# Joining products of a CNN-attention block cut into 32x64 pieces with idle products beside them, and the last pair's output products split around its variance

**Trace summary.** The page is one execution under the profiler, slowest core; times in us unless marked ns, Lnnn a source line. Parts: engine busy times, 40 slices in busy tenths (PEclk is TensorE's granted clock), DMA queues, the critical chain, the costliest instruction groups (busy, mean ns, idle before and its releaser), DMA issues.

```text
span 76.0 us, 1773 instructions; the slowest of 8 cores (74.1 to 76.0 us)
## 1 busy us (share of the span) xinstructions
PE 66.4 (87%) x746; PEld 40.4 (53%) x746; DVE 37.2 (49%) x100; ACT 44.9 (59%) x77; POOL 6.8 (9%) x16
## 2 busy tenths in 40 slices
PE   4997999999698967998999999999898899979640
PEld 4864589555296734754667256434333332668410
DVE  4500045926559340450996200660998995655130
ACT  6000699048695396447783743644979897346940
POOL 7100940750000000000000000000000000000000
PEclk9999999999999999999999999999999999999999
DMA  0979989100000000000000000000000000000002
GB/s 10 100 221 290 318 269 327 62 0 0 0 0 0 13 0 0 0 0 0 0 0 4 0 9 0 0 9 0 0 0 0 0 0 9 0 0 0 9 0 78
DMA packets 1256, 3.28 MB, mean 43 GB/s; under 512 B 272, under 2 KB 528, under 8 KB 1248
## 3 DMA queue, kind: packets, MB, share of 16 engines
q1 hardware_dynamic: 1248, 3.16, 15.0%
HBM read 3.02 MB, written 0.15 MB: 42 GB/s over the span
## 4 chain that ended last, share of the span: by engine, by line
PE 63%; ACT 16%; DVE 7%; DMA 7%; issue 3%; ACTq 1%; SPq 0%; DVEq 0%
PE ps L488 7%; DMA pack_x_sb<-pack_x 7%; PE ps L341 5%; PE ps L479 5%; PE ps L579 4%; PE ps L297 4%; PE ps L518 3%; PE ps L442 3%; PE ps L301 3%; PE ps L503 3%; ACT dt L732 3%; PE ps L497 2%; PE ps L395 2%; PE ps L326 2%; PE ps L469 2%
## 5 line engine op out<-in xcount | busy, mean ns | idle before, releaser
L297 PE MATMUL ps<-idle 128*128 128x128 f32 x50 | 8.2, 311 | 1.0 <-DVE idle L792 1.0
L297 PEld LDWEIGHTS ps<-idle 128*128 128x128 f32 x50 | 7.5, 219 | 1.5 <-DVE idle L792 1.0
L488 PE MATMUL ps<-x_tok,pack_d_sb 64*64 64x288 f32 x96 | 7.0, 412 | 0.1
L341 PE MATMUL ps<-xa,pack_q_sb 128*32 128x288 f32 x48 | 6.4, 406 | 0.0
L341 PE MATMUL ps<-xb,pack_q_sb 128*32 128x288 f32 x48 | 6.4, 407 | 0.0
L950 DVE SCALAR_TENSOR_TENSOR yb<-xc,pack_c_sb,zs 128x576 f32<-128x576 f32 x4 | 3.2, 813 | 5.9 <-ACT xc L724 5.9
L488 PEld LDWEIGHTS ps<-x_tok,pack_d_sb 64*64 64x64 f32 x96 | 3.2, 132 | 3.5 <-issue 2.2
L724 ACT ACTIVATE xc<-ps,pack_c_sb 128x576 f32<-128x576 f32 x4 | 3.0, 742 | 3.3 <-PE ps L488 3.3
L301 PE MATMUL ps<-sq,mean 128*128 128x288 f32 x12 | 3.8, 427 | 0.8 <-ACT sq L700 0.6
L649 ACT ACTIVATE sq<-ps 128x288 f32<-128x288 f32 x2 | 0.8, 412 | 5.8 <-PE ps L317 5.8
L732 ACT ACTIVATE dt<-ps,pack_c_sb 128x576 f32<-128x576 f32 x4 | 2.7, 738 | 2.5 <-PE ps L503 2.5
(11 more groups left out here) (194 smaller groups left out, 139.2 us busy)
## 6 DMA issues: line engine op xcount, KB each, us to landing
pack_r_sb<-pack_r SPq DMA_DIRECT2D x1, 966.5 KB, 9.3
pack_d_sb<-pack_d SPq DMA_DIRECT2D x1, 544.0 KB, 10.6
pack_q_sb<-pack_q SPq DMA_DIRECT2D x1, 408.0 KB, 6.5
pack_c_sb<-pack_c SPq DMA_DIRECT2D x1, 373.5 KB, 11.1
pack_b_sb<-pack_b SPq DMA_DIRECT2D x1, 330.0 KB, 5.9
pack_x_sb<-pack_x SPq DMA_DIRECT2D x1, 288.0 KB, 5.2
out<-fin SPq DMA_DIRECT2D x2, 72.0 KB, 1.6
pack_a_sb<-pack_a SPq DMA_DIRECT2D x1, 34.5 KB, 1.8
```

Source lines behind the costliest of these rows:

```text
L297: mm(ps[:, b, 0:P], idle[:], idle[:], start=True, stop=True)
L341: last = mm(bank(CONV_BANK[g], HALF, slice(C * t, C * (t + 1))), weights[:, k, a], (xb if a else xa)[:, HH * c + k:HH * (c + 1) + k, 0:G], ...
L488: last = mm(bank(2 * SLOT[d] + kind, HALF, part_rows(h)), w_conv[rows, k, block], window(d, k)[rows], start=(begins and k == 0), stop=(k = ...
```

**Timings so far.**

| what | value |
|---|---|
| time, median of 3 runs | 77.47 us (77.42 to 78.05) |
| profiled execution, its own time | 77.76 us |
| its span on the slowest core (5) | 76.0 us (other cores 74.1 to 75.4) |
| granted TensorE clock, mean of each core | 0.988 to 1.000 |
| busy share of the span | PE 87%, ACT 59%, DVE 49%, POOL 9% |
| chain that ended last, by engine | PE 63%, ACT 16%, DVE 7%, DMA 7%, issue 3% |
| tail on VectorE: product of the first pair with its deviations, then two additions | starts 64.17, takes 0.76; the additions 0.46 each, to 65.99 us |
| the `dt` products of direction 3 on VectorE (L984) | 62.46 to 63.29 us |

**Reference program.**

```python
# first block, its middle
x_cnn = sp_ia * x_cnn
x = jnp.concatenate([x_cnn, attn], axis=1)
x = gelu(conv1x1(x, cat_w, cat_b))
y = x + inp
x = conv1x1(ln2d(y, n2_g, n2_b), f1_w, f1_b)
...
# second block: four directions, then layer norm and an MLP
y = dt * jnp.sum(Bs * Cs, axis=-1, keepdims=True) + xc * D
y = y * jax.nn.silu(z)
y = _ln(y, nrm_g, nrm_b)
y = y @ out_w
...
agg = (o1 + flip(o2) + flip(o3) + flip(o4)) / 4.0
x = agg + shortcut
h = _ln(x, ln2_g, ln2_b)
h = gelu(h @ w1 + b1) @ w2 + b2
return h + shortcut
```

**Modification.**

`joined` multiplied 128x128 weights by 288 columns, once for each c. It now multiplies only the blocks that are not zero: four pieces of 32 rows by 64 outputs, each in its own part of the TensorE array. The `cm` part goes in two halves of 144 columns, each waiting for its own half of `cm`. One idle product stands after the `vs` part and four after the `cm` part.

In the tail, the output products of the second pair are taken apart: the part from `yb` is issued ahead of the pair's variance and the part from `dt` behind it. The outputs of the first pair move behind the centring of direction 3 and behind the wait for the first deviations. `centre(2, yb)` no longer waits for `dt`. The PSUM banks of the outputs, of the last layer norm, of the hidden layer and of the last product are exchanged accordingly.

```diff
--- before.py
+++ after.py
@@ -223,13 +223,13 @@
         SLOT = (0, 2, 3, 1)
         STATE_SLOTS, STEP_SLOTS, SUM_SLOTS, CENTRE_SLOTS = (0, 3), ((2, 0), (1, 0)), ((2, 0), (2, 3)), (2, 1, 2, 0)
 
-        VARL_BANKS, OUT_BANKS = ((2, 3), (4, 5)), ((6, 7), (2, 3))
+        VARL_BANKS, OUT_BANKS = ((2, 3), (4, 5)), ((2, 3), (6, 7))
 
         def bank_pair(b):
 
             return ps[:, b[0]:b[0] + 2, 0:HALF]
 
-        CEN2_BANKS, VAR2_BANKS, HID_BANKS, W2_BANKS = (6, 7), (5, 4), ((0, 1, 2, 3), (4, 5, 6, 7)), (0, 1)
+        CEN2_BANKS, VAR2_BANKS, HID_BANKS, W2_BANKS = (2, 3), (0, 1), ((4, 5, 6, 7), (0, 1, 2, 3)), (4, 5)
         COLS = [slice(HALF // 2 * c, HALF // 2 * (c + 1)) for c in range(2)]
         Q4 = [slice(C * r, C * (r + 1)) for r in range(R)]
         ZEROED = 7
@@ -390,16 +390,23 @@
                 pe.wait_ge(sg_ready, c + 1)
                 mm(quarter(bank(SI2_BANKS[c]), c), part("si2"), quarter(sg, c), start=True, stop=True).then_inc(sp_ready, 1)
 
-            def joined(c, weights, data, start):
-
-                return mm(bank(CAT_BANKS[c]), weights[:, P * c:P * (c + 1)], data[:], start=start, stop=not start)
+            def joined(weights, data, q, start, stop):
+
+                for a in range(2):
+                    for c in range(2):
+                        rows, first = Q4[2 * a + c], P * c + 2 * C * a
+                        last = mm(bank(CAT_BANKS[c], HALF, part_rows(a))[:, q], weights[rows, first:first + 2 * C], data[rows, q],
+                                  start=start, stop=stop)
+                        if stop and a == 1:
+                            last.then_inc(cat_ready, 1)
 
             pe.wait_ge(mix_ready, 2)
-            for c in range(2):
-                joined(c, w_mix[:, P:], vs, True)
-            pe.wait_ge(cm_ready, 2)
-            for c in range(2):
-                joined(c, part("cat_cnn"), cm, False).then_inc(cat_ready, 1)
+            joined(w_mix[:, P:], vs, slice(0, HALF), True, False)
+            keep_warm(1, SI1_BANKS[0])
+            for n in range(2):
+                pe.wait_ge(cm_ready, n + 1)
+                joined(part("cat_cnn"), cm, COLS[n], False, n == 1)
+            keep_warm(4, SI1_BANKS[0])
 
 
             for c in range(2):
@@ -562,7 +569,7 @@
             centre(3, yb, stop=False)
 
 
-            def by_pixel(g, banks, weights, summands, crossed, signal):
+            def by_pixel(g, banks, weights, data, crossed, start=True, stop=True):
 
                 for kind in range(KINDS):
                     for d, b in zip((2 * g, 2 * g + 1), banks):
@@ -570,36 +577,30 @@
                             col = token_phase(d, kind, h)
                             r = R - 1 - col if FLIP_W[d] else col
                             at = h ^ kind if crossed else h
-                            for n, t in enumerate(summands):
-                                src = grid(t[part_rows(at), d, kind])
-                                if FLIP_H[d]:
-                                    src = src[:, ::-1]
-                                if FLIP_W[d]:
-                                    src = src[:, :, ::-1]
-                                last = mm(bank(b, HALF, Q4[r]), weights[part_rows(at), at], src, start=(n == 0), stop=(n == len(summands) - 1))
-                last.then_inc(signal, 1)
-
-            def variance_of(g):
-                by_pixel(g, VARL_BANKS[g], m64, (sqs,), True, varL_in)
-
-            def output_of(g):
-                by_pixel(g, OUT_BANKS[g], w_out, (yb, dt) if g else (yb,), False, out_in)
+                            src = grid(data[part_rows(at), d, kind])
+                            if FLIP_H[d]:
+                                src = src[:, ::-1]
+                            if FLIP_W[d]:
+                                src = src[:, :, ::-1]
+                            last = mm(bank(b, HALF, Q4[r]), weights[part_rows(at), at], src, start=start, stop=stop)
+                return last
 
             pe.wait_ge(sqL_ready, 2)
-            variance_of(0)
+            by_pixel(0, VARL_BANKS[0], m64, sqs, True).then_inc(varL_in, 1)
             pe.wait_ge(v_ready, 3)
+            centre(2, yb, stop=False)
             pe.wait_ge(u_ready, 3)
-            centre(2, yb, stop=False)
             centre(2, dt, start=False)
-            pe.wait_ge(v_ready, DIRS)
-            output_of(0)
             for kind in range(KINDS):
                 pe.wait_ge(u_ready, DIRS + kind)
                 centre(3, dt, (kind,), start=False)
             pe.wait_ge(rsL_ready, 1)
-            output_of(1)
+            by_pixel(0, OUT_BANKS[0], w_out, yb, False).then_inc(out_in, 1)
+            pe.wait_ge(v_ready, DIRS)
+            by_pixel(1, OUT_BANKS[1], w_out, yb, False, stop=False)
             pe.wait_ge(sqL_ready, 5)
-            variance_of(1)
+            by_pixel(1, VARL_BANKS[1], m64, sqs, True).then_inc(varL_in, 1)
+            by_pixel(1, OUT_BANKS[1], w_out, dt, False, start=False).then_inc(out_in, 1)
 
             pe.wait_ge(acc_ready, 2)
             for c in range(2):
@@ -612,7 +613,7 @@
             for c in range(2):
                 pe.wait_ge(sq2_ready, c + 1)
                 mm(quarter(bank(VAR2_BANKS[c]), c), mean32[:], quarter(sq2, c), start=True, stop=True).then_inc(var2_in, 1)
-            keep_warm(WARM[6], 3)
+            keep_warm(WARM[6], 6)
             pe.wait_ge(w1g_ready, 1)
             for c in range(2):
                 pe.wait_ge(tn2_ready, c + 1)
```

**Forecast.** It took join and tail to lie on the chain that ends last, with VectorE the tail's next limit: 0.25 + 1.0 = 1.25 us, 77.47 - 1.25 = 76.2, plus 0.1 for joints: 76.3 us, range 75.8 to 77.0.

**Outcome.** Run time went down by 0.56%.

| | before | after |
|---|---|---|
| time, median of 21 runs each | 77.46 us | 77.34 us |
| ratio of the times, 95% interval | 1 | 0.9944 (0.9922 to 0.9966) |
| profiled execution, its own time | 77.76 us | 78.25 us |
| its span on the slowest core; core 0 | 76.0; 74.9 us | 76.4; 74.7 us |
| granted TensorE clock of the cores | 0.988 to 1.000 | 0.989 to 1.000 |

The ratio leaves out runs in which some cores ran at a lower clock; the changed kernel had more of them among its 21, so the two medians lie closer together than the ratio. The change makes the kernel faster by 0.56%: 77.46 x 0.0056 = 0.43 us (0.26 to 0.60).

The account below looks back on a forecast made before the run.

Parts of the forecast that it names:

- the idle products cost nothing: Join: the idle products end before the sum y is ready, about one microsecond after the join, so add no time.
- the pieces shorten the join by 0.25 us: Join: the last half of cm takes about 0.5 instead of 0.77 us; the GELU starts near 26.3, 0.25 us less.
- the last squares run on, and the second deviations come about 1.0 us earlier: Tail: ScalarE runs on without a gap, the variance starts at 64.87, the deviations near 65.65 instead of 66.62 us.
- the first pair's output near 64.4, VectorE free near 66.2, the next product there: Tail: after the later first output, 0.76 + 2 x 0.46 us on VectorE; next product near 66.2 instead of 67.22, 1.0 us less.
- The way to a slower kernel: Granted clock falls after the small pieces; centring y (1.25 us) and its variance (1.21 us) double: about 78.7 us; slower 0.05.

**Why the prediction was wrong.**

The prediction was 76.3 us, 1.2 us less than before, from 0.25 us in the join and 1.0 us in the tail. The measured gain is 0.43 us (0.26 to 0.60), a ratio of 0.9944; the lengths in the trace make it 0.53. The direction was right and the size was not: the join gave -0.04 instead of +0.25, the tail 0.57 instead of 1.0.

**Main cause.** In the join (from the second gate product to the first square behind the joining products) the idle 128x128 product that the change puts between pieces of 32x64 stood in the path and used up all that the pieces saved: the join took 4.75 us, against 4.71 before, 4.38 with that one product taken out and 4.39 with the same idle columns in pieces of 32x64. In the tail (from the first pair's variance to the last addition) the gain comes from centring direction 3 ahead of the first pair's output: the last squares start 2.49 us after the first variance instead of 3.17, and the second deviations come 0.83 us earlier. Only 0.57 us of that reach the end, because TensorE takes its products in order: the output that was moved back waits for that whole centring and reaches VectorE at 3.23 us instead of 2.60. With that output left out of the last layer norm, which waits for it, the tail took 11.15 instead of 11.41 us, and the whole 0.83 us reached the end (11.98 - 11.15).

With the first pair's output put back in front of that centring the tail took 11.98 us, as before the change. That run does not give the whole 0.57 us to the order alone: its first output started 0.27 us later than in the kernel before, as it waits for a PSUM bank, and the second output, still split around the variance, made up about as much.

**Step: "the idle products cost nothing".** This failed for one of them. The forecast looked at the four behind the joining products; these did end as the products of y started (27.05 us on core 0). The one between the `vs` and the `cm` pieces stands in the path: it started only near the end of the first pieces (24.82), and the `cm` pieces only near its own end (25.24), 0.21 us after both halves of `cm` were there (25.03). With idle work of the same number of columns but in pieces of 32x64 the join took 4.39 us, so the other shape was the price, not the idle columns. The Trainium skill, "TensorEngine Tiling (Array Packing)", section "Tiling Modes" (Key Properties), gives a reason: changing the tiling mode, not just the tile, drains TensorE. The traces agree with it: with the idle product in another mode than its neighbours the join was 0.36 us longer than with idle pieces in the mode of the neighbours. They do not separate such a drain from the need of the 128x128 product for the whole array.

**Step: the pieces shorten the join by 0.25 us.** This was right about the pieces, and hidden by the idle product. With that one product taken out, the first GELU started 2.18 us after the second gate product instead of 2.41 before, 0.23 us less; the whole join went from 4.71 to 4.38, 0.33 us less, as the two GELUs also took 0.89 instead of 0.99 us. Each GELU took the same 0.50 us as before, but both banks are now ready at once and the second no longer waits for its own.

**Step: the last squares run on, and the second deviations come about 1.0 us earlier.** Nearly right. The squares had no gap, and the deviations began 4.22 us after the first variance instead of 5.05, 0.83 us earlier. The forecast had 65.65 - 61.57 = 4.08; the 0.14 us between are a variance that started at 3.40 instead of the forecast's 64.87 - 61.57 = 3.30, behind the outputs in TensorE's queue, and 0.82 us instead of 65.65 - 64.87 = 0.78 from its start to the deviations.

**Step: the first pair's output near 64.4, VectorE free near 66.2, the next product there.** This is the largest miss of the tail. The forecast's 64.4 fits an output that starts as the first deviations end (62.83 + 0.74 = 63.57 in the trace before) and reaches VectorE 0.82 us later, as it did there. But in the new order the output stands behind the centring of direction 3 in TensorE's queue, and on core 0 the last products of that centring started at 62.95 us, after the first deviations were done (62.88). So the output started only at 63.29, and its product on VectorE began 3.23 us after the first variance, not 64.4 - 61.57 = 2.83. About 0.1 us of the 0.41 between 62.88 and 63.29 can be put down to the change of shape from 64x64 to 64x32, an estimate; the rest is the order.

VectorE then had the first pair's sum at 65.93 us, and the centring of that sum on TensorE (0.76 us), which lay in a gap before, now stood between the sum and the second pair; the forecast had no term for it. With the sum left out of the last layer norm the tail took 11.15 instead of 11.41 us: 0.26 of the missing 0.43 us. The 0.14 us of the deviations are most of the rest.

**The way to a slower kernel**, a lower granted clock behind the small pieces: it was 1.00 from 24 to 29 us on core 0 of the changed kernel as in the one before, and without the idle product in between as well. No run showed a price of the pieces in the clock.

**What to carry to other kernels.**

When products are cut into small pieces, look at the shapes next to each other in TensorE's queue: here one idle product of another shape between two groups of pieces cost more (0.37 us) than the pieces saved (0.33), and idle work in the shape of its neighbours cost 0.01. When a product is moved forward in an in-order queue, follow what is moved back, here the first pair's output, through every engine to the next point where both meet; the gain is what is left there, 0.57 us of the 0.83 us by which the deviations came earlier.

**What was not expected of the hardware.**

- An idle product of another shape than its neighbours costs time even though nothing depends on it. The 128x128 idle product took 0.42 us from its start to that of the next pieces, four 32x64 idle pieces of as many columns 0.21 us, and the join was 0.36 us longer with the first (4.75 against 4.39).
- Two GELUs of 128x288 on ScalarE take 0.50 us each, but 0.89 us together when both banks are ready at the start: they overlap by about 0.1 us.
